# Squares summed by one whole fp32 product, the next keys ahead of the last downs, a high part and a comparison moved

## The diff under test

The sums of squares: `ones` is a whole 128x128 stationary instead of one column, and each sum is one product of it with two neighbouring columns of `peaks` (gates and ups of pair r, downs of pair r-1) where there were two products into one column. GpSimd clears `peaks` at the start, since two of its columns are never written. The flag is a pair of bf16 values read as one integer. TensorE projects the keys of group 1 ahead of the last downs instead of behind them. ScalarE takes the second half of the second values' weights after the last high part instead of before it. VectorE does comparison 1 right after the hidden block of pair 0, before its low part. In group 0 the low part of the early attended block comes ahead of the difference of the values.

```diff
@@ -129,8 +129,8 @@
             raw=([P, RAW_SLOTS, SLOT_TILES, HID], F32), rope_sb=([P, 2, SEQ], F32),
             mask_sb=([P, 4 * P], F32), identity=([P, P], F32), small_sb=([P, 4 * PAIRS], F32), ds_sb=([P, HID], F32), stats=([P, TILES, 6], F32),
             moments=([P, TILES, 2], F32), var_eps=([P, TILES], F32), power=([P, TILES], F32),
-            rstd=([P, TILES], F32), peaks=([P, 2 * PAIRS], F32), ones=([P, 1], F32),
-            flags=([1, PAIRS + 1], F32), zeros=([P, HID], BF16), table_set=([P, 1], F32))
+            rstd=([P, TILES], F32), peaks=([P, 2 * PAIRS + 2], F32), ones=([P, P], F32),
+            flags=([1, 2 * PAIRS + 2], BF16), zeros=([P, HID], BF16), table_set=([P, 1], F32))
 
         with ExitStack() as ff:
             gu_hi, gu_lo, d_hi, d_lo, gated, h32, h_hi, h_lo = tensors(
@@ -243,6 +243,14 @@
                 engine.wait_ge(proj_ready, UNITS * KV_HEADS)
             else:
                 engine.wait_ge(wo_ready, TILES * (n - 1))
+
+        def peak_at(r, which):
+
+            return 2 * r + 3 * which
+
+        def flag_of(r):
+
+            return flags[0:1, 2 * r:2 * r + 2].bitcast(I32)
 
         def unit_bank(u):
             heads = 1 if u == KEYS else 2
@@ -442,21 +450,20 @@
             def sum_squares(r):
 
 
+
                 parts = [(0, r)] * (r < PAIRS) + [(1, r - 1)] * (r > 0)
                 for which, of in parts:
                     pe.wait_ge(peak_done[which], of + 1)
                 if r > 0:
 
                     pe.wait_ge(flag_done, r)
-                for n, (which, of) in enumerate(parts):
-                    mm = nc.tensor.matmul(bank[FLAG_BANK][0:1, r:r + 1], ones[:], peaks[:, 2 * of + which:2 * of + which + 1],
-                                          start=n == 0, stop=n == len(parts) - 1)
-                mm.then_inc(squares_summed, 1)
+                nc.tensor.matmul(bank[FLAG_BANK][:, 2 * r:2 * r + 2], ones[:], peaks[:, 2 * r:2 * r + 2],
+                                 start=True, stop=True).then_inc(squares_summed, 1)
 
             def by_flag(r, work):
 
                 pe.wait_ge(flag_done, r + 1)
-                large_ones = pe.value_load(flags[0:1, r:r + 1].bitcast(I32))
+                large_ones = pe.value_load(flag_of(r))
                 with pe.If_ne(pe.to_reg(large_ones), 0):
                     work(r, True)
                 with pe.Else():
@@ -628,11 +635,12 @@
                 by_flag(r, feed_forward)
             sum_squares(PAIRS)
             scores(0)
+            project(1, KEYS)
             by_flag(PAIRS, feed_forward)
             for g in range(KV_HEADS - 1):
                 if g > 0:
                     scores(g)
-                for u in range(UNITS):
+                for u in range(UNITS) if g > 0 else (QUERIES_A, QUERIES_B):
                     project(g + 1, u)
                 for i in TP_ORDER:
                     transpose_probs(g, i)
@@ -672,10 +680,12 @@
                 if r > 0:
 
                     act.wait_ge(peak_done[which], r)
+                else:
+                    act.wait_ge(ones_set, 1)
                 first, last = (0, GU_TILES) if which == 0 else (GU_TILES, SLOT_TILES)
                 src = integers(r, first, last)
                 nc.scalar.activation(squares[which][:, 0:(last - first) * HID], src.rearrange("p t c -> p (t c)"),
-                                     ACT.Square, accum_out=peaks[:, 2 * r + which:2 * r + which + 1]
+                                     ACT.Square, accum_out=peaks[:, peak_at(r, which):peak_at(r, which) + 1]
                                      ).then_inc(peak_done[which], 1)
 
             def silu(r):
@@ -771,9 +781,10 @@
                     find_peak(r + 1, 0)
                 silu(r)
                 if r + 1 == PAIRS:
-                    for piece in range(2):
-                        piece_high("v", 1, piece)
+                    piece_high("v", 1, 0)
                 h_high(r)
+                if r + 1 == PAIRS:
+                    piece_high("v", 1, 1)
                 if 1 <= r < 1 + UNITS:
                     rotated_high(0, r - 1)
                 if r == PAIRS - 2:
@@ -828,13 +839,13 @@
 
             def compare(r):
                 dve.wait_ge(squares_summed, r + 1)
-                nc.vector.tensor_scalar(flags[:, r:r + 1], bank[FLAG_BANK][0:1, r:r + 1], EXACT_SQUARES, None,
+                nc.vector.tensor_scalar(flags[:, 2 * r:2 * r + 2], bank[FLAG_BANK][0:1, 2 * r:2 * r + 2], EXACT_SQUARES, None,
                                         ALU.is_ge).then_inc(flag_done, 1)
 
             def low_if_large(r):
 
                 dve.wait_ge(flag_done, r + 1)
-                large_ones = dve.value_load(flags[0:1, r:r + 1].bitcast(I32))
+                large_ones = dve.value_load(flag_of(r))
                 with dve.If_ne(dve.to_reg(large_ones), 0):
 
                     if r >= 2:
@@ -994,7 +1005,8 @@
                 values_low(0, t)
             value_difference(0)
             for r in range(PAIRS):
-                compare(r)
+                if r != 1:
+                    compare(r)
                 low_if_large(r)
                 if r + 1 < PAIRS:
                     cast_gate_or_up(r + 1, 0)
@@ -1008,6 +1020,9 @@
 
                     compare(PAIRS)
                 hidden(r)
+                if r == 0:
+
+                    compare(1)
                 h_low(r)
                 if 1 <= r < 1 + UNITS:
                     rotated_low(0, r - 1)
@@ -1045,10 +1060,10 @@
                 if g == 0:
                     for t in range(TILES):
                         values_low(1, t)
+                attended_low(g, EARLY)
+                if g == 0:
                     value_difference(1)
-                if g == 0:
                     value_difference_low(1)
-                attended_low(g, EARLY)
             attended_low(KV_HEADS - 1, LATE)
 
 
@@ -1074,7 +1089,8 @@
             pool.wait_ge(identity_cleared, 1)
             nc.gpsimd.affine_select(identity[:], identity[:], [[-1, P]], ALU.not_equal, 1.0, base=0,
                                     channel_multiplier=1).then_inc(identity_set, 1)
-            nc.gpsimd.memset(ones[:], 1.0).then_inc(ones_set, 1)
+            nc.gpsimd.memset(ones[:], 1.0)
+            nc.gpsimd.memset(peaks[:], 0.0).then_inc(ones_set, 1)
             pool.wait_ge(power_set, 1)
             for t in range(TILES):
                 pool.wait_ge(eps_added, t + 1)
```

## What the kernel has to compute

```python
x = L0_attn_x                                    # (8, 256, 512) fp32
xn = _layernorm(x, axis=-1)
x = x + attention(xn, wq, wk, wv, wo) + ffn(xn)
# attention: 32 query heads, 8 key/value heads of 128, RoPE, window of 128 keys
q, k, v = xn @ wq, xn @ wk, xn @ wv
scores = jnp.einsum('bqhgd,bshd->bhgqs', rope(q), rope(k)) * sm_scale
attn = jax.nn.softmax(jnp.where(allowed, scores, neg), axis=-1)
out = jnp.einsum('bhgqs,bshd->bqhgd', attn, v) @ wo
# ffn: 1792 wide, int32 weights (-1, 0 or 1) with a scale for each row
hidden = silu(xn @ (gate_t * gate_s).T) * (xn @ (up_t * up_s).T)
out = hidden @ (down_t * down_s).T
```

## Baseline

| | before |
|---|---|
| time, median of 3 (lowest to highest) | 212.28 us (211.96 to 212.8) |
| profiled execution: its own time, its span | 211.91 us, 210.0 us |
| TensorE busy, share of the span | 203.6 us, 97% |
| VectorE, ScalarE, GpSimd busy | 72%, 64%, 61% |
| granted TensorE clock, all cores | 1.0 of full speed |
| chain that ended last: TensorE's share | 92% |
| mean busy share of the DMA engines, 40 to 46, 52 to 54, 58 to 59, 59 to 60 us | 1.00, 1.09, 0.95, 0.34 |
| DMA issues of the next query and key weights (1280 KB): issued, first used by ScalarE | 47.72 us, 58.99 us |

### One profiled run, no edit

The page is one execution under the profiler, slowest core; times in us unless marked ns, Lnnn a source line. Parts: engine busy times, 40 slices in busy tenths (PEclk is TensorE's granted clock), DMA queues, the critical chain, the costliest instruction groups (busy, mean ns, idle before and its releaser), DMA issues.

```text
span 210.0 us, 3883 instructions; the slowest of 8 cores (208.8 to 210.0 us)
## 1 busy us (share of the span) xinstructions
PE 203.6 (97%) x1359; PEld 182.0 (87%) x1359; DVE 151.7 (72%) x405; ACT 134.1 (64%) x304; POOL 129.0 (61%) x85
## 2 busy tenths in 40 slices
PE   7899989999997999999999999999999999999994
PEld 2598979999986998998998899899899989988784
DVE  3767677786626897899599399679939958976642
ACT  2469978778679858477585566556738556745520
POOL 1406000000065999998998989798798979769600
PEclk9999999999999999999999999999999999999999
DMA  5899999999973992680185076048116400000002
GB/s 146 289 253 289 346 338 318 340 327 160 332 267 119 287 271 87 181 263 9 21 264 169 0 254 200 0 140 268 44 23 209 172 2 2 3 0 0 0 3 100
DMA packets 6790, 34.12 MB, mean 162 GB/s; under 512 B 880, under 2 KB 1392, under 8 KB 3824
## 3 DMA queue, kind: packets, MB, share of 16 engines
q1 hardware_dynamic: 6768, 33.83, 51.5%
HBM read 33.31 MB, written 0.52 MB: 161 GB/s over the span
## 4 chain that ended last, share of the span: by engine, by line
PE 92%; ACT 2%; DVE 2%; DMA 1%; issue 1%; POOL 0%; DVEq 0%
PE bank L501 27%; PE bank L597 20%; PE bank L409 12%; PE bank L375 11%; PE bank L438 5%; PE bank L567 3%; PE bank L553 3%; PE bank L545 3%; PE bank L569 2%; PE bank L575 2%; DMA acc<-x 1%; ACT wo_hi L700 1%; PE bank L577 1%; PE bank L420 1%; DVE stats L964 1%
## 5 line engine op out<-in xcount | busy, mean ns | idle before, releaser
L1088 POOL TENSOR_TENSOR qk_lo<-raw,qk_hi 128x1024 fp32r<-128x1024 f32 (+1 forms) x23 | 47.7, 2091 | 42.2 <-ACT qk_hi L700 39.6
L409 PE MATMUL bank<-xt_hi,gu_hi 128*128 128x256 f32 x112 | 27.7, 287 | 0.0
L501 PE MATMUL bank<-xt_hi,qk_hi 128*128 128x256 f32 x160 | 25.9, 284 | 0.0
L501 PE MATMUL bank<-xt_lo,qk_hi 128*128 128x256 f32 x160 | 25.2, 280 | 0.1
L501 PE MATMUL bank<-xt_hi,qk_lo 128*128 128x256 f32 x160 | 25.2, 279 | 0.0
L409 PE MATMUL bank<-xt_lo,gu_hi 128*128 128x256 f32 x98 | 23.6, 279 | 0.0
L957 DVE TENSOR_TENSOR at_lo<-bank,at_hi 128x512 fp32r<-128x512 f32 x16 | 11.0, 688 | 15.6 <-ACT at_hi L745 15.6
L700 ACT ACTIVATE qk_hi<-raw 128x1024 fp32r<-128x1024 f32 (+1 forms) x23 | 21.0, 925 | 1.7 <-DMA raw<-qk 1.6
L501 PEld LDWEIGHTS bank<-xt_hi,qk_hi 128*128 128x128 f32 x160 | 21.5, 188 | 0.5 <-ACT xt_hi L752 0.3
L501 PEld LDWEIGHTS bank<-xt_lo,qk_hi 128*128 128x128 f32 x160 | 21.5, 188 | 0.3 <-issue 0.3
L409 PEld LDWEIGHTS bank<-xt_hi,gu_hi 128*128 128x128 f32 x112 | 21.1, 188 | 0.6
(11 more groups left out here) (164 smaller groups left out, 541.3 us busy)
## 6 DMA issues: line engine op xcount, KB each, us to landing
raw<-qk SPq DMA_DIRECT2D x7, 1280.0 KB, 6.9
raw<-wo SPq DMA_DIRECT2D x8, 1024.0 KB, 6.4
raw<-gate_up SPq DMA_DIRECT2D x7, 1024.0 KB, 14.3
raw<-down SPq DMA_DIRECT2D x7, 512.0 KB, 14.6
raw<-qk SPq DMA_DIRECT2D x5, 256.0 KB, 6.9
raw<-wv SPq DMA_DIRECT2D x2, 512.0 KB, 8.9
raw<-wv SPq DMA_DIRECT2D x1, 1024.0 KB, 7.8
acc<-x SPq DMA_DIRECT2D x2, 256.0 KB, 3.2
```

The costliest lines, as they stand in the source:

```text
L409: nc.tensor.matmul(ff_bank(r, which)[:, f * SEQ:(f + 1) * SEQ], gu_hi[:, r % 2, 2 * which + f, kb * P:(kb + 1) * P], x_part[:, kb, :], sta ...
L501: mm = nc.tensor.matmul(unit_bank(u)[:, h, :], w[:, tile, kb * P:(kb + 1) * P], x_part[:, kb, :], start=(n, kb) == (0, 0), stop=(n, kb) == ...
L1088: nc.gpsimd.tensor_tensor(lo[:, tiles, :], raw[:, slot_of((kind, n)), tiles, :], f32(hi[:, tiles, :]), ALU.subtract).then_inc(w_lo_done[ki ...
```

## A guess before measuring

TensorE (97% busy) was taken to bound the kernel. The first two gains were expected lost at late weights, leaving 0.95 us from the end of the feed-forward: 212.28 - 0.95 = 211.3 us, range 210.4 to 212.0.

## Timing with the edit

Run time stayed within half a per cent, down by 0.24%.

| | before | after |
|---|---|---|
| time, median (18 and 20 executions) | 212.46 us | 211.97 us |
| ratio after to before, 95% interval | | 0.9976 (0.9966 to 0.9987) |
| span of the profiled execution, slowest core | 210.0 us | 209.5 us |
| median span of the 8 cores in it | 209.65 us | 209.25 us |

The kernel became faster by 0.24%, or 0.5 us of 212.5. All times here are medians of the executions in which no die (half of the cores) was slowed; the others, two of the 20 of the kernel before in this table, took about 230 us and more. The top of the page of the changed kernel shows the same kind of program: TensorE is busy for 97% of the span and its clock was granted in full.

What follows compares the result with a forecast made beforehand.

Steps and rivals of the forecast that it cites:

- TensorE bounds the kernel and that only waits and small products count: Whole kernel: TensorE is 97% busy, so only its waits can be won; the change attacks three places.
- the wait of the second comparison goes, worth 0.9 us: Pair 1: TensorE's 0.63 us idle for the second comparison, with a slow first product behind it, about 0.9 us.
- one small product saves 0.1 to 0.2 us: Sums of squares: an estimated 0.1 to 0.2 us saved in each of eight.
- both gains are lost at ScalarE's late weights: Last squares: they follow query and key weights landing at 58.95, so the comparison's and small products' gains should be lost.
- 62.6 had been said: Last squares: a TensorE 2 us early waits for them until about 62.6, where it was before.
- the keys fill a hole of 1.1 to 1.4 us ahead of the last downs: Last downs: the keys (12 products, 1.40 us) fill the hole, downs run at once, TensorE some 1.4 us ahead.
- the high part, moved ahead of half of the values' weights, comes 0.85 us sooner and sets the gain of the whole program: Last high part, no longer behind the values' weights' second half: other engines only 0.85 us ahead; program keeps 0.85 to 0.95.
- 64.2 had been said: Last high part: goes from 65.07 to about 64.2 us.
- group 2's queries have no slack at the bank that VectorE frees: Second group, queries' projection: needs the bank VectorE frees with at_lo; no slack, TensorE waits about 0.5 us.
- the sum: Whole kernel: 212.28 - 0.95 = 211.3 us.
- the two places that were written off: Pair 1's comparison wait (about 0.9 us) and the squares' small products (0.1 to 0.2 us each), expected lost at late weights.
- the place that was to carry it: From the last squares on: earlier high part and keys in the hole, the program keeping 0.85 to 0.95 us.

## Looking back

### Why the prediction was off

**The main cause of the measured outcome.** The kernel gained about 1.0 us per core in the feed-forward, from the whole product for the squares and the earlier comparison, and lost 0.68 us behind it. That leaves 0.3 us on the median core; the slowest core of an execution, which sets the time, gained 0.5, as core starts and late weights count there too, and this rest was not taken apart. Run alone, the product shortened the feed-forward by 0.83 us on the quickest core and the comparison by 0.49 (in the time of the kernel neither is clear of noise, with 0.9994 and 0.9983). The whole change has 1.09 and not their sum of 1.32: about 0.1 us of the difference is the addresses, of which more below, and TensorE's new wait in pair 2 (0.41 us) is where gains of both can go. Of the loss behind the feed-forward, 0.40 us comes from the addresses: the larger stationary of ones pushed every tensor behind it by 480 bytes, and 60 products of a projection took 7.07 us instead of 7.01. With 32 bytes more behind the small tensors they took 7.01 us again and the ratio to the kernel before went from 0.9976 to 0.9964 (the intervals of the two overlap); the kernel before with nothing but those 480 bytes got slower, at 1.0023 (1.0006 to 1.0039). The other 0.28 us comes from the keys ahead of the last downs: with the keys put back the stretch behind the feed-forward was that much shorter on the median core. The time of that run did not fall (212.11 us), and why is not shown.

**That TensorE bounds the kernel and that only waits and small products count** was right for what was won (97% busy before and after). Of what was lost, 0.40 us was neither: the projections' own products became slower.

**That the wait of the second comparison goes, worth 0.9 us,** was right for pair 1. That comparison 2 still stands behind the low part of pair 1, which waits for ScalarE's high part, was not seen: TensorE then waited 0.41 us in pair 2, and with the comparison alone 0.49 us was left on the quickest core.

**That one small product saves 0.1 to 0.2 us** was right: 0.14 us in six of the eight sums, 0.09 in the first and the last.

**That both gains are lost at ScalarE's late weights** is the step that failed first. It made a rule of one core. On core 0 of the kernel before, ScalarE waited 1.61 us for the next query and key weights, which came at 58.99 us, and the last squares and the last SiLU hung on them; on the other seven cores ScalarE was done with the last squares 1.5 to 1.9 us before TensorE came for them (0.16 us on core 0). In the profile of the changed kernel seven of eight cores did not wait at the last squares, though they came about 1 us sooner; the eighth lost 0.31 us there. Where weights did come late the step held to the tenth: with nothing changed but the product for the squares, TensorE on core 2 waited for the last squares until 62.61 us, and 62.6 had been said. Five cores of that run lost time at the last downs too (0.59 to 1.14 us), with the high part behind ScalarE's late work. Whether the changed kernel was spared this by its moved keys and high part, or by weights that landed sooner in its profiled execution (56.3 to 58.8 us, 57.7 to 59.0 in that run), is open. Late weights are a matter of the core and the execution: of the seven profiled executions of all kernels, the slowest core had waited over 1 us for them in four.

**That the keys fill a hole of 1.1 to 1.4 us ahead of the last downs** failed for the same reason: seven of eight cores of the kernel before had no wait there. On them the keys only made the downs later (2.31 us behind the early scores of group 0, and 1.15 with the keys put back), VectorE's scaling waited 0.61 us for these, and the low part that frees the bank came late enough for TensorE to wait 0.29 us. Nor could the hole on core 0 carry the forecast: two cores without it had a span of 209.9 us, and core 0 had 210.0.

**That the high part, moved ahead of half of the values' weights, comes 0.85 us sooner and sets the gain of the whole program** was right for a late core and wrong for the program. With the keys put back, a core whose weights came at 58.94 us had its high part at 64.17 us, where core 0 of the kernel before had it at 65.07 and 64.2 had been said. But on core 1 of the kernel before the high part had waited for the hidden block and not for those weights (64.88 us, with 0.28 us of idle time ended by VectorE), so there was nothing of that size to win.

**That group 2's queries have no slack at the bank that VectorE frees** was right as a place: TensorE waits there, 0.29 us and not 0.5.

**What the sum left out** is the address of the tensors, 0.40 us behind the feed-forward and about 0.1 in it. The diff shows it: `ones` goes from one column to 128, ahead of all weights in the list of tensors. The prediction priced the larger stationary by its weight loads alone.

So the forecast was a gain of 0.95 us and 0.5 us was measured. The direction was right, but not for the reason given: the gain came from the two places that were written off, and the place that was to carry it, the end of the feed-forward, cost time on most cores against the kernel before.

### What to carry to other kernels

Read a wait on all cores before a sum rests on it: the page shows the slowest core, which may be the slowest just because of that wait. When a small tensor grows, look at where the ones behind it come to lie, or pad it, and compare the time of untouched groups before and after. A wait that is removed by moving one step forward often turns up at the next step of the same kind; look at what holds that one.

### What the runs showed of the hardware

The start of a tensor within the partition changes TensorE's speed a little: with the large tensors at 0 or 512 bytes from their places in the kernel before (32 bytes past a multiple of 64) 60 products of 256 columns took 7.01 us, at 480 bytes (a multiple of 64) 7.07. That is 1 ns of 117 in each, on every core. The moving operand of these products had not moved, their stationary had. The output products, with 512 columns, took 5.48 us in both kernels. Whether the place within 64 bytes or a longer stretch counts was not tried. The Trainium skill, "SBUF — State Buffer", section "Operand start alignment", states that an operand must start at a multiple of its element size and calls this a rule of legality, not of speed. Both places obey it; the trace shows that the speed differed.

A product with a stationary of one column (and one moving column) cost more than one with 128 (and two moving columns). In the first sum of squares, which is one product in both kernels, it was 0.55 us from the last neighbour ahead to the second behind, and 0.46 with the whole product; with two of the small ones it was 0.60.

Some single cores begin late, at a lower clock. With the keys put back, core 7 had this (window, its length, busy time of TensorE, its weight loads, VectorE, ScalarE and GpSimd, granted clock, DMA share, GB/s):

```profile
4.00:8.00 4.00, 1.98 (x10) 0.89 (x8) 2.86 (x9) 0.00 (x0) 1.34 (x2) 0.91 0.92 194
8.00:10.00 2.00, 2.00 (x7) 1.25 (x8) 1.19 (x3) 1.50 (x3) 1.29 (x1) 0.50 0.96 350
10.00:12.00 2.00, 2.00 (x14) 1.77 (x13) 2.00 (x4) 1.78 (x4) 0.00 (x0) 0.83 1.08 341
```

TensorE had been idle for half of the 4 us before, and then ran at 0.50 of its clock, the lower level of 1.2 GHz; its first gate product came at 23.29 us, against 21.69 to 22.24 on the others. (A late begin is not always the clock's: with the product alone, core 1 had it at 23.10 us and the full clock.) The Trainium skill, "TensorE: Matmul & The Clock Gate", part 1, names the two levels of 1.2 and 2.4 GHz. The rows agree, with 0.50 of full speed here and 1.0 over the whole span of most cores. Of 240 spans of the kernel before (30 executions of 8 cores, measured beside these runs) 25 had a mean clock below 0.997, with a median of 210.6 us against 209.6 for the others, and in 13 of the 30 such a core was the slowest. In the trace above this time was lost in the first 12 us, where the change has nothing to win.
